# Own products of a step placed between the turning of its edge rows and its edge products

### What does this kernel compute?

```
x_l = (x @ W_l + b_l).reshape(n, H, F)
x_r = (x @ W_r + b_r).reshape(n, H, F)
...
src = jnp.concatenate([src0, jnp.arange(n, dtype=src0.dtype)])
dst = jnp.concatenate([dst0, jnp.arange(n, dtype=dst0.dtype)])
ea = jnp.concatenate([edge_attr, loop_attr], axis=0)
e_emb = (ea @ W_e).reshape(-1, H, F)
m = jax.nn.leaky_relu(x_l[src] + x_r[dst] + e_emb, NEG_SLOPE)
alpha = jnp.einsum('ehf,hf->eh', m, att)
```

### What does the change do?

The own products of step n move from behind the edge products of step n−1 to between the turnings and the edge products of step n. ScalarE's and VectorE's blocks are put in the same order; on VectorE the selection for step n+1 now follows the own scores of step n, ahead of the edge scores of step n. What is computed, and by which engine, stays.

```diff
--- before.py
+++ after.py
@@ -1181,14 +1181,12 @@
                         ins = nc.tensor.matmul(to, node_id[0:1, :], onesP[0:1, 0:R], start=False, stop=True)
                     ins.then_inc(first_sum, 1)
                     turn_own(0)
-                    own_rows(0)
                     for n in range(NS):
                         turn_edges(n)
                         if n + 1 < NS:
                             turn_own(n + 1)
+                        own_rows(n)
                         edge_tiles(n)
-                        if n + 1 < NS:
-                            own_rows(n + 1)
 
                 @block.scalar
                 def _(act):
@@ -1221,14 +1219,12 @@
                             A.activation(y[:, g % 2, 0:t1 - t0, :], z_bank(g)[:, 0:(t1 - t0) * HF].rearrange("p (t c) -> p t c", c=HF), ACT.Copy, scale=SLOPE).then_inc(y_ok, 1)
 
                     turned_own(0)
-                    leaky(0, OWN)
                     for n in range(NS):
                         turned_edges(n)
                         if n + 1 < NS:
                             turned_own(n + 1)
+                        leaky(n, OWN)
                         leaky(n, EDGE)
-                        if n + 1 < NS:
-                            leaky(n + 1, OWN)
 
                 @block.vector
                 def _(dve):
@@ -1273,13 +1269,11 @@
                         v.tensor_reduce(to, lz[:, kind, :, :].rearrange("p t (h f) -> p t h f", h=HEADS), AX.X, ALU.add).then_inc(scored, 1)
 
                     expand(0)
-                    scores(0, OWN)
                     for n in range(NS):
+                        scores(n, OWN)
                         if n + 1 < NS:
                             expand(n + 1)
                         scores(n, EDGE)
-                        if n + 1 < NS:
-                            scores(n + 1, OWN)
 
 
         def segment_max(tag, windows):
```

### What did one profiled run look like?

One profiled execution on the slowest core, in us unless ns is written; L12 is line 12 of the kernel. 1 busy time (PEld: TensorE's weight loads), 2 busy tenths in 40 slices (PEclk: granted clock), 3 DMA queues, 4 the chain that ended last, 5 costly groups with the idle time before them and its releaser, 6 DMA issues. The chain is left out here.

```text
span 5191.8 us, 87147 instructions
## 1 busy us (share of the span) xinstructions
PE 4139.6 (80%) x27186; PEld 3591.2 (69%) x27186; DVE 3632.4 (70%) x9778; ACT 2012.0 (39%) x4938; POOL 2560.2 (49%) x2806
## 2 busy tenths in 40 slices
PE   5710677758888999999489999998788778887888
PEld 5610566757786666666377777788788778877888
DVE  8977578857776888888789999977344434444554
ACT  6835344434443333333244444456122212221222
POOL 0010777667774666666100000014777577757775
PEclk9955778778888999999789999975888888888888
DMA  8023677757774444444122222235566556655665
GB/s 216 7 40 78 154 186 187 181 122 156 160 158 107 105 105 105 104 104 104 31 63 53 53 54 52 51 90 141 124 135 136 116 123 136 135 120 120 135 135 114
DMA packets 1642255, 583.18 MB, mean 112 GB/s; under 512 B 1548519, under 2 KB 1574950, under 8 KB 1641578
## 3 DMA queue, kind: packets, MB, share of 16 engines
q1 hardware_dynamic: 921158, 297.65, 25.3%
q10 hardware_dynamic: 636612, 195.74, 16.2%
q0 software_dynamic: 84064, 84.64, 8.8%
HBM read 381.77 MB, written 209.21 MB: 114 GB/s over the span
## 5 line engine op out<-in xcount | busy, mean ns | idle before, releaser
L2002 POOL DMA_INDIRECT early<-node_g,src_w x1173 | 1114.6, 950 | 426.2 <-issue 356.5
L2219 POOL DMA_INDIRECT early<-node_g,src_w x782 | 759.4, 971 | 296.7 <-issue 248.8
L2784 POOL TENSOR_TENSOR fbt_c<-x_sb,fbln 128x128 f32<-128x128 f32 x56 | 22.3, 399 | 1026.2 <-DVE fbln L2860 1026.2
L1115 POOL DMA_INDIRECT fscat<-node_g,early x392 | 370.6, 946 | 287.7 <-PE bank L1147 136.6
L1221 ACT ACTIVATE fsy<-bank 128x512 f32<-128x512 f32 x448 | 243.8, 544 | 439.3 <-DVE fslz L1264 155.7
L2263 PE MATMUL bank<-l0S,l0msg 128*128 128x128 f32 x1568 | 277.8, 358 | 152.3 <-DVE l0S L2361 62.3
L2263 PEld LDWEIGHTS bank<-l0S,l0msg 128*128 128x128 f32 x1568 | 267.8, 270 | 159.5 <-issue 92.4
L2554 PE MATMUL bank<-early,faS 128*128 128x256 f32 x1568 | 357.8, 386 | 0.0
L1264 DVE TENSOR_TENSOR fslz<-bank,fsy 128x512 f32<-128x512 f32 x448 | 267.0, 621 | 117.6 <-ACT fsy L1221 105.7
L2554 PEld LDWEIGHTS bank<-early,faS 128*128 128x128 f32 x1568 | 296.5, 192 | 73.8 <-issue 34.9
L2044 PE MATMUL bank<-l3S,l3msg 128*128 128x128 f32 x1568 | 230.9, 316 | 104.0 <-issue 64.5
(11 more groups left out here) (363 smaller groups left out, 10924.8 us busy)
## 6 DMA issues: line engine op xcount, KB each, us to landing
edge_h<-early SPq DMA_DIRECT2D x280, 224.0 KB
node_g<-amax ACTq DMA_DIRECT2D x224, 224.0 KB
early<-edge_h SPq DMA_DIRECT2D x168, 256.0 KB
early<-node_g,src_w POOLq DMA_INDIRECT x1955
l0msg<-edge_a ACTq DMA_DIRECT2D x56, 256.0 KB
l0msg<-edge_h SPq DMA_DIRECT2D x56, 256.0 KB
l1msg<-edge_h SPq DMA_DIRECT2D x56, 256.0 KB
alpha<-edge_h SPq DMA_DIRECT2D x56, 256.0 KB
```

The source lines that it names most:

```text
L1115: pool.indirect_dma_start(out=cat[:, s, t, 0:F], out_offset=None, in_=node_g, in_offset=bass.IndirectOffsetOnAxis(ap=src_i[:, col], axis=0 ...
L2002: pool.indirect_dma_start(out=ring[:, n % RING, t, :], out_offset=None, in_=table_in, in_offset=bass.IndirectOffsetOnAxis(ap=src_w[:, n * ...
L2219: pool.indirect_dma_start(out=ring[:, n % RING, t, :], out_offset=None, in_=table_in, in_offset=bass.IndirectOffsetOnAxis(ap=src_w[:, n * ...
```

### What were the times without the change?

| | before |
|---|---|
| time, median of 3 | 5194.01 us (5192.87 to 5198.39) |
| span of the profiled execution | 5191.8 us |
| stretch 1613 to 2526 us (score stage): TensorE busy | 876.71 of 913.00 us |
| the same: VectorE / ScalarE / GpSimd busy | 771.44 / 355.85 / 575.43 us |
| the same: granted TensorE clock | 0.99 of full speed |

### What did the forecast say?

TensorE was taken to set the score stage's pace, at 16.16 us a step. Saving 55 × 0.25 = 14 us, less 5.2 once, gives 9 us: 5185 us expected, between 5172 and 5199.

### Faster or slower?

Run time stayed within half a per cent, down by 0.39%.

| | before | changed |
|---|---|---|
| time, median of 5 | 5194.02 us (5192.87 to 5198.39) | 5175.7 us (5169.96 to 5181.64) |
| ratio | | 0.9961, 95% interval 0.9949 to 0.9974 |
| span of the profiled execution | 5191.8 us | 5168.6 us |
| score stage, first gather on GpSimd to end of VectorE's last reduce | 2529.78 − 1603.86 = 925.9 us | 2507.68 − 1600.40 = 907.3 us |

The change makes the kernel 18 us faster. The score stage alone is 18.6 us shorter; the rest of the 23 us between the two spans lies in other stages, which move from execution to execution (in a second profile of the changed kernel the first gather starts at 1611.98 instead of 1600.40 us, and its stage again lasts 907.0 us).

What follows compares the result with a forecast made beforehand.

Steps and rivals of the forecast that it cites:

- The give-back: Score stage, TensorE at the turning: waits about 0.35 us a step for VectorE's selection, in place of 0.62.
- which gains about 0.25 us a step: Score stage, each step on TensorE: the new wait replaces the old one; 55 × 0.25 = 14 us saved.
- the prediction's cap: Score stage: the wait for ScalarE's copy of the edge rows goes, saving at most 55 × 0.62 = 34 us.
- The one-time cost: Score stage, step 0: own products no longer run under the first gather, 5.78 − 0.62 = 5.2 us lost once.
- the two terms: Score stage: 14 us gained over 55 steps at 0.25 us each, and 5.2 us lost once at step 0.
- The slower case: Score stage, VectorE and ScalarE loop 0.5 us longer: step 16.4 us, kernel about 5213 us; chance of slower 0.15.

### Why was the prediction right, and where its sum was short?

**Main cause: ScalarE's copy of the turned edge rows left TensorE's path.** In each of the 56 steps TensorE turns (transposes) the gathered edge rows, ScalarE copies them to SBUF, and TensorE multiplies them with the weights (edge products); the products of the node rows (own products) do not need that copy. In the old order the edge products followed the turning directly and waited for the copy, 0.62 us a step, 35.0 us over the stage. In the new order 5.8 us of own products stand there. The measured step of the score stage went from 16.16 to 15.77 us, and the stage from 925.9 to 907.3 us, which is the 18 us of the kernel (5194.0 to 5175.7 us). That it is the copy was shown by making it twice in each step: in the old order the kernel took 5258.3 us beside 5197.3 without, in the new order 5180.98 beside 5181.0.

**The give-back was where it was forecast.** The prediction had said that, in the new order, VectorE builds the selection (the 0/1 matrix that the next turning multiplies with) behind the own scores, so that the turning would wait for it, about 0.35 us a step, with the selection ready 12.2 us after the first own product. The trace has 0.33 us and 12.19 us. With the selection put ahead of the own scores the wait goes, the step is 15.28 us and the kernel took 5151.6 us beside 5181.0 for the changed one. So the change realises 0.39 of the 0.88 us a step (16.16 − 15.28) that its new order on TensorE allows; the rest is given back by the order on VectorE.

**What was mis-sized: "which gains about 0.25 us a step".** It measured 0.39. The prediction took the recorded idle time of TensorE as the price of a wait, 0.62 less 0.35. The price is read from starts of products instead. The kernel before, around its wait, and at the seam from edge to own products:

```profile
2015.98 0.60 PE L1129 MATMUL bank<-ident,fsself_n 128*128 128x128 f32 x4
...
2017.20 0.70 PE L1173 MATMUL bank<-Wlr,fscatT 128*128 128x256 f32 x2 [0.62 <-ACT fscatT L1212]
...
2017.73 0.60 PE L1174 MATMUL bank<-Wea,fseaT 65*128 65x256 f32 x2
...
2022.93 0.59 PE L1174 MATMUL bank<-Wea,fseaT 65*128 65x256 f32 x2
...
2023.46 0.28 PE L1160 MATMUL bank<-b_row,fsones 3*128 3x256 bf16 x1
```

From the last turning to the next product it took 17.20 − 15.98 = 1.22 us, and with the change, where own products follow at once, 0.53 (2017.16 − 2016.63). The first edge product took 0.53 us to the next start, behind own products 0.43. So the old wait, recorded as 0.62, cost 0.69 + 0.10 = 0.79 us. This is an estimate: no run has edge products right behind the turning without a wait, and the own products stand in for them. At the new wait the last edge product is followed after 0.92 us, where the old order had 0.53: 0.39 us more. The difference is 0.40 us, the measured 0.39. The rows show what the recorded idle time misses: product rows overlap (0.59 us recorded for a pair that starts every 0.43), so the idle time between a recorded end and the next start leaves out the part that a stream would have overlapped. The Trainium skill ("TensorE: Matmul & The Clock Gate", "Step-by-step: what each phase is for") says that the drain of one product overlaps the fill of the next in a stream, and that an isolated one cannot hide it. The Trainium skill ("Perfetto Trace Analysis", "Tensor Engine Instruction (MATMUL, LD_WEIGHTS)") says that TensorE's recorded ends are estimated. The traces fit both, though no run shows that the part left out is drain: the new wait, recorded as 0.33 us, costs 0.49, which is 0.92 against 0.43 us from start to start at the same seam once the selection is built first.

With the price of the wait fell the prediction's cap, that at most 55 × 0.62 = 34 us would be saved: with the new order and the selection built ahead of the own scores the kernel took 5151.6 us, 46 us less than the kernel before beside it (5197.3 us).

**The one-time cost was mis-sized too.** The prediction charged 5.2 us for the own products of the first step, which no longer run under GpSimd's first gather of edge rows. By the stage it was about 3 us: 55 × 0.39 = 21.5, and 18.6 came out. The trace of the kernel before shows that these products outlasted the gather:

```profile
1603.86 0.94 POOL L1115 DMA_INDIRECT fscat<-node_g,early  x1 [43.07 <-POOLq L2185]
...
1612.97 1.22 PE L1161 MATMUL bank<-Wself,fsselfT 128*128 128x256 f32 x2
...
1622.82 0.42 PE L1143 MATMUL bank<-ident,fscat 128*64 128x128 f32 x1
...
1629.19 0.70 PE L1173 MATMUL bank<-Wlr,fscatT 128*128 128x256 f32 x2 [0.45 <-ACT fscatT L1212]
```

They ran with the granted TensorE clock at 0.50 of full speed (1608 to 1622 us), the level of 1.2 GHz, and a pair took 1.22 us instead of the 0.70 of the later steps. They held TensorE until the first turning at 1622.82, 18.96 us after the first gather, and that row names no wait for the gathered rows. In the changed kernel the first turning waits for the gathered rows alone:

```profile
1600.40 0.94 POOL L1115 DMA_INDIRECT fscat<-node_g,early  x1 [42.45 <-POOLq L2179]
...
1616.46 0.42 PE L1143 MATMUL bank<-ident,fscat 128*64 128x128 f32 x1 [8.54 <-DMA fscat<-node_g,early]
...
1622.82 0.70 PE L1161 MATMUL bank<-Wself,fsselfT 128*128 128x256 f32 x2
...
1628.39 0.59 PE L1173 MATMUL bank<-Wlr,fscatT 128*128 128x256 f32 x2
```

It starts 16.06 us after the first gather, 2.9 us earlier, and the own products behind it run at a granted clock of 0.98 (1622 to 1640 us). The first edge product comes 1628.39 − 1600.40 = 27.99 us after the first gather, in the kernel before 1629.19 − 1603.86 = 25.33. So the trade cost 2.7 us by these rows. No run tried this term by itself.

**Together**, the two terms were 0.14 × 55 = 8 us and some 2 us short, which is why 18 us came where 9 were forecast. Both erred the same way; that 5175.7 us still lay in the range of 5172 to 5199 is owed to the range's width, and the prediction had held a change within 0.2% as likely (0.43) as a gain beyond it (0.42). The direction, the mechanism and the place of the new wait were right. The slower case, a loop over VectorE and ScalarE that is 0.5 us longer than added up, did not come: the selection was forecast 12.2 us after the first own product and ended after 12.19.

### What carries over to other kernels?

When one engine must wait for another to copy what it has just produced, put independent work of the same step between, and then look at once for what else that reorders: here an in-order engine got a new neighbour in front of the work that the next step waits for, and moving that one item, VectorE's selection, was worth more (29 us) than the change itself (18 us). Price a wait of TensorE from start to start, against the same seam without a wait, and not by its recorded idle time.

### What did the runs show of the hardware that was not expected?

With ScalarE's copy made twice in each step of the old order, the stage grew by 63.7 us. The longer wait gives about 57 of them, 1.03 to 1.04 us in each of 55 steps. The other 7.0 us lie in four steps of the profiled execution, which take 18.88, 18.88, 18.88 and 19.15 us in place of 17.20; in each of these the granted clock is 0.91, in the steps between 1.00. One of them by stretches of 17 us, and the stretch behind it (columns: stretch, its length, busy time and instructions of PE, PEld, DVE, ACT and POOL, granted clock, DMA share, GB/s):

```profile
2040.00:2057.00 17.00, 16.84 (x70) 11.38 (x71) 12.04 (x15) 5.53 (x12) 9.47 (x10) 0.90 0.42 94
2057.00:2074.00 17.00, 15.35 (x73) 10.15 (x72) 13.65 (x16) 7.32 (x14) 10.40 (x11) 1.00 0.41 99
```

TensorE is busy for 16.84 us in the first and 15.35 in the second, for 70 recorded products against 73: some take longer. The 0.90 is the mean of the stretch; the clock has two levels, 2.4 GHz (1.00) and 1.2 GHz (0.50), so a part of the stretch was granted the lower one. The timeline shows where:

```profile
2040.16 0.70 PE L1173 MATMUL bank<-Wlr,fscatT 128*128 128x256 f32 x2 [1.65 <-ACT fscatT L1215]
...
2041.13 0.60 PE L1173 MATMUL bank<-Wlr,fscatT 128*128 128x256 f32 x2
...
2042.00 1.04 PE L1173 MATMUL bank<-Wlr,fscatT 128*128 128x256 f32 x2
...
2043.69 1.06 PE L1173 MATMUL bank<-Wlr,fscatT 128*128 128x256 f32 x2
...
2045.39 0.61 PE L1173 MATMUL bank<-Wlr,fscatT 128*128 128x256 f32 x2
```

The wait ends at 2040.16; at 2042.00 a pair of products takes 1.04 us in place of 0.60, and at 2045.39 it is back at 0.61. The steps between have the same wait and keep the clock. Stretches of 100 us of the kernel before and of the changed one, with waits of 0.62 and 0.33 us, show 1.00 throughout the stage's middle (1640 to 2440 us). This is one trace of that kernel, and what exactly lets the clock fall was not tried.
